# Two deformable convolutions on one core: 64x64 interpolation matmuls for all taps, and a gather table with two pixel rows per entry

**Profiler page.** The page is one execution under the profiler, slowest core; times in us unless marked ns, Lnnn a source line. Parts: engine busy times, 40 slices in busy tenths (PEclk is TensorE's granted clock), DMA queues, the critical chain, the costliest instruction groups (busy, mean ns, idle before and its releaser), DMA issues. The chain is left out here.

```text
span 8662.8 us, 204240 instructions
## 1 busy us (share of the span) xinstructions
PE 6836.2 (79%) x64497; PEld 4399.5 (51%) x64497; DVE 6552.6 (76%) x14322; ACT 4915.5 (57%) x9503; POOL 5298.3 (61%) x6423
## 2 busy tenths in 40 slices
PE   6799889888888888888889776577777777777770
PEld 2488667666666666666666665222222222222220
DVE  7677788888888888888888644577777777777773
ACT  3222188888888888888888411344444444444441
POOL 1100177777777777776777511577777777777770
PEclk8899989999999999999999888788888888888885
DMA  5322287787778787777778688677777777777778
GB/s 220 132 70 71 73 190 179 184 188 174 185 178 189 177 188 177 186 186 175 182 178 183 184 227 220 199 229 232 228 229 231 228 229 231 227 230 231 229 223 320
DMA packets 659711, 1687.67 MB, mean 195 GB/s; under 512 B 77880, under 2 KB 85816, under 8 KB 648512
## 3 DMA queue, kind: packets, MB, share of 16 engines
q1 hardware_dynamic: 404719, 819.38, 38.0%
q0 software_dynamic: 226384, 806.38, 31.7%
q10 hardware_dynamic: 27648, 50.34, 1.6%
HBM read 1425.35 MB, written 250.46 MB: 193 GB/s over the span
## 5 line engine op out<-in xcount | busy, mean ns | idle before, releaser
L1736 POOL DMA_INDIRECT f_got<-table,f_index x2312 | 2276.2, 985 | 745.0 <-issue 731.3
L1813 DVE SCALAR_TENSOR_TENSOR f_samp<-f_got,f_wts,f_samp 128x128 f32<-128x128 f32 x6912 | 1976.4, 348 | 622.9 <-ACT f_samp L1670 460.8
L935 POOL TENSOR_TENSOR s_prodp<-s_prodp 128x384 f32<-128x384 f32 (+1 forms) x2048 | 1494.6, 730 | 834.6 <-DVE s_prodp L1181 621.1
L1012 PEld LDWEIGHTS s_ps_s<-s_fx,s_tent 64*128 64x128 f32 x24576 | 1517.0, 196 | 484.8 <-ACT s_tent L1076 264.7
L1012 PE MATMUL s_ps_s<-s_fx,s_tent 64*128 64x96 f32 x24576 | 1663.6, 286 | 88.0 <-ACT s_tent L1076 52.3
L1071 ACT ACTIVATE s_dist<-s_px,s_jcol 128x512 f32<-128x512 f32 x2304 | 1630.7, 708 | 39.0 <-issue 34.0
L1076 ACT ACTIVATE s_tent<-s_dist 128x512 f32<-128x512 f32 x2304 | 1430.0, 621 | 261.4 <-PE s_ps_s L1017 189.3
L1670 ACT ACTIVATE f_samp<-f_got,f_wts 128x128 f32<-128x128 f32 x2312 | 738.3, 390 | 1208.4 <-DMA f_got<-table,f_index 1173.4
L1181 DVE TENSOR_TENSOR s_prod<-s_ps_s,s_roww 128x768 f32<-128x768 f32 x1280 | 1199.2, 949 | 226.7 <-PE s_ps_s L1012 142.8
L1181 DVE TENSOR_TENSOR s_prodp<-s_ps_s,s_roww 128x768 f32<-128x768 f32 x1024 | 972.2, 949 | 318.1 <-PE s_ps_s L1017 151.1
L1194 DVE TENSOR_REDUCE s_samp<-s_prod 128x128 f32<-128x768 f32 x1280 | 1205.0, 942 | 0.0
(11 more groups left out here) (210 smaller groups left out, 7593.5 us busy)
## 6 DMA issues: line engine op xcount, KB each, us to landing
s_px<-px_pos SPq DMA_DIRECT2D x1152, 512.0 KB, 6.5
table<-n_turned POOLq DMA_DIRECT2D x64, 1024.0 KB, 27.8
f_got<-table,f_index POOLq DMA_INDIRECT x2312, 3.8
o_win<-off SPq DMA_DIRECT2D x66, 330.0 KB, 3.0
f_win<-h SPq DMA_DIRECT2D x65, 330.0 KB, 5.6
s_fx<-fx SPq DMA_DIRECT2D x128, 160.0 KB, 7.4
f_y<-y SPq DMA_DIRECT2D x64, 320.0 KB, 4.3
ym_pos<-o_ym POOLq DMA_DIRECT2D x65, 288.0 KB, 2.4
```

The source lines that it names most:

```text
L935: nc.gpsimd.tensor_tensor(row(to, wide), row(to, wide), row(by, wide), ALU.add).then_inc(add_s, 1)
L1012: ins = nc.tensor.matmul(at(slice(0, C)), tent[own, l % TENTS, t * 128:(t + 1) * 128], fx[own, j, r0:r0 + count, g:g + CPG], start=True, s ...
L1736: pool.indirect_dma_start(got[:, g, t], None, table, bass.IndirectOffsetOnAxis(index[:, j, q:q + 1], 0)).then_inc(got_ld[g], 16)
L1813: ins = nc.vector.scalar_tensor_tensor(out, src, w, out, ALU.mult, ALU.add)
```

**Old kernel.**

| profiled execution | value |
|---|---|
| its own time, us | 8664.62 |
| span, us | 8662.8 |
| TensorE matmul busy | 6836.2 us (79%) |
| VectorE busy | 6552.6 us (76%) |
| GpSimd busy | 5298.3 us (61%) |
| ScalarE busy | 4915.5 us (57%) |
| mean granted TensorE clock | 0.883 of full speed |
| table stores | 64 of 1024 KB, median 27.8 us from issue to landing |

**Task.**

```python
# layer 0: modulated deformable convolution, 8 groups of 16 channels, 9 taps
py = hh + ky + off_y; px = ww + kx + off_x            # one position per group, tap and pixel
val = (v00 * w00 + v01 * w01 + v10 * w10 + v11 * w11) * mask   # bilinear, four corners
out = einsum('bgckhw,ogck->bohw', val, wr) + b
x = x + relu(out) + feat_arm

# layer 1, on _gn(x): a plain deformable convolution beside two convolutions with batch norm
offset = conv3x3(x, w_off, b_off)                      # one position per tap and pixel, all channels alike
sampled = v00*(1-ly)*(1-lx) + v01*(1-ly)*lx + v10*ly*(1-lx) + v11*ly*lx
d_out = einsum('bckhw,ock->bohw', sampled, w_d) + b_d
out = relu(batchnorm(conv3x3(x, w1, b1), g1, beta1))
out = batchnorm(conv3x3(out, w2, b2), g2, beta2)
x = x + relu(d_out + out)
```

**Change tried.** The interpolation now divides every matmul of the usual path into two 64x64 tiles, for all nine taps, with the same source rows for both pixel rows where the tap isn't in the middle row. A table entry holds one column of two pixel rows (1 KB) and entries of neighbouring columns are neighbours in HBM; the gather still brings 2 KB per pixel and tap, which now are two entries, by an index that counts elements. The corner weights are reordered accordingly.

```diff
                         first, count = reach(s, slow)
-                        ky = s // GP // 3 - 1
-                        if not slow and ky == 0:
+                        same = s // GP // 3 == 1
+                        if not slow:
                             pe.sem_inc(spare, 1)
                         for t in range(TILES):
                             for h in range(2):
                                 own = slice(h * W, (h + 1) * W)
                                 at = lambda px: ps_s[px, l % 3, h, t, 0:count * CPG].rearrange("p (r c) -> p r c", c=CPG)
-                                if slow or ky != 0:
-                                    r0 = first + (0 if slow else t)
+                                if slow:
                                     ins = nc.tensor.matmul(at(slice(0, C)), tent[own, l % TENTS, t * 128:(t + 1) * 128],
-                                                           fx[own, j, r0:r0 + count, g:g + CPG], start=True, stop=True)
+                                                           fx[own, j, 0:count, g:g + CPG], start=True, stop=True)
                                     continue
                                 for odd in range(2):
-                                    px, r0 = slice(odd * W, (odd + 1) * W), odd + t
+                                    px, r0 = slice(odd * W, (odd + 1) * W), first + t + (odd if same else 0)
                                     ins = nc.tensor.matmul(at(px), tent[own, l % TENTS, t * 128 + odd * W:t * 128 + (odd + 1) * W],
                                                            fx[own, j, r0:r0 + count, g:g + CPG], start=True, stop=True)
...
+    d["columns"] = nc.dram_tensor("columns", (B * TW * TW + 2, 2, C), F32, kind="Internal").ap()
...
-                    table = d["table"][ds(n, 1)].rearrange("a y x k c -> (a y) x k c")
+                    table = columns_of(n)
                     for y in range(2):
-                        for x in range(2):
-                            for r in range(2):
-                                rows = table[r + 1 - y:r + 1 - y + H].rearrange("(t q) x k c -> q x t k c", q=2)
-                                pool.dma_start(rows[0, 1 - x:1 - x + W, :, 2 * y + x], turned[r * W:(r + 1) * W, j]).then_inc(table_st, 16)
+                        for r in range(2):
+                            rows = table[r + 1 - y:r + 1 - y + H].rearrange("(t q) x k c -> q x t k c", q=2)
+                            pool.dma_start(rows[0, 1:1 + W, :, y], turned[r * W:(r + 1) * W, j]).then_inc(table_st, 16)
...
-            table = d["table"].rearrange("b y x k c -> (b y x) (k c)")
+            table = d["columns"].rearrange("(n x) k c -> n (x k c)", x=2)
...
                     pool.indirect_dma_start(got[:, g, t], None, table,
-                                            bass.IndirectOffsetOnAxis(index[:, j, q:q + 1], 0)).then_inc(got_ld[g], 16)
+                                            bass.IndirectOffsetOnAxis(index[:, j, q:q + 1], 1)).then_inc(got_ld[g], 16)
...
-                lk.link(nc.vector.tensor_scalar(index[:, j], flat[:], base[:, ds(st, 1)], None, ALU.add))
+                lk.link(nc.vector.tensor_scalar(index[:, j], flat[:], base[:, ds(st, 1)], float(2 * C), ALU.add, ALU.mult))
...
-                        ins = nc.vector.tensor_tensor(wts[:, j, 2 * y + x], a[:, 0], b[:, 1], ALU.mult)
+                        ins = nc.vector.tensor_tensor(wts[:, j, 2 * x + y], a[:, 0], b[:, 1], ALU.mult)
```

More of the change, by code:

```diff
@@ L1244, in sem, with columns_of @@
             return keep[-1]
+        def columns_of(n):
+            own = d["columns"][ds(n * TW * TW, TW * TW)]
+            return own.rearrange("(y x) k c -> y x k c", x=TW)
         g_avg, ident = sb("n_gavg", [C, C]), sb("n_ident", [C, C])
         w1, b1 = sb("n_w1", [C, K, C]), sb("n_b1", [C, 1])
-        zeros = sb("n_zeros", [TW, 4 * C])
+        zeros = sb("n_zeros", [TW, 2 * C])
         x1 = sb("n_x1", [C, 2, HW])
@@ L1453, in _ @@
             with pool.Fori(0, B) as n:
-                table = d["table"][ds(n, 1)].rearrange("a y x k c -> (a y) x (k c)")
+                table = columns_of(n).rearrange("y x k c -> y x (k c)")
                 for e in (0, TW - 2, TW - 1):
                     pool.dma_start(table[e], zeros[:]).then_inc(zero_st, 16)
+                for e in (0, TW - 1):
                     pool.dma_start(table[1:TW - 2, e], zeros[0:TW - 3]).then_inc(zero_st, 16)
@@ L1462, in _ @@
                     pool.dma_start(y_rows[64:128, r], zeros[0:64, 0:W]).then_inc(zero_st, 16)
-            pool.wait_ge(zero_st, 16 * 10 * B)
+            pool.dma_start(d["columns"][B * TW * TW:].rearrange("e k c -> e (k c)"), zeros[0:2]).then_inc(zero_st, 16)
+            pool.wait_ge(zero_st, 16 * (9 * B + 1))
             with pool.Fori(0, B // 2) as i:
@@ L1484, in _ @@
                     pool.sem_inc(y1_stored, 1)
-                    pool.wait_ge(table_st, 128 * n + 128)
+                    pool.wait_ge(table_st, 64 * n + 64)
                     pool.sem_inc(turned_free, 1)
```

**After the run.** New time over old: 1.026, so slower.

The changed kernel takes 8862.99 us (median of 4 runs, 8835.59 to 8879.01), 1.026 times the kernel before (95% interval 1.0219 to 1.0300), whose median is now 8634.38 us, with a fourth run. The forecast was slower, 8760 us. The profiled execution of the changed kernel has a span of 8869.3 us, 206.5 us more than the one before.

A forecast was written before the change was run, and what follows sets the result against it. The prediction took TensorE to set the sampling stage's pace, with its instruction stream seeming not to keep up. From 8622 us, +250 for sampling and -100 for the table gave about 8770; it predicted 8760 us, range 8330 to 8930.

The forecast's parts named there:

- That stalls grow with the instructions: Sampling stage: the 1536 converted steps behave like the 768 64x64 ones, each going from 1.14 to 1.37 us on TensorE.
- The sampling term: Sampling stage: converted interpolation steps add about 350 us on TensorE, taken as +250 us because some overlaps its other work.
- The table term: Norm stage: halved table stores remove most of TensorE's 86 us of waits and end about 20 us earlier, -100 us.
- The gathers: Gather stage: 2 KB per pixel and tap, 2312 issues at 985 ns and 731 us of issue stay; no change.
- The other side: Sampling stage: issue stalls don't grow with 64x64 matmuls, saving about 275 us; kernel about 8260 us; chance of faster 0.40.

**Why the prediction was right, and where its size was off.**

**The main cause.** The kernel became slower because TensorE, which sets the pace of the sampling stage, ran out of instructions. Dividing every interpolation matmul into two 64x64 tiles made 24,576 more matmuls, and the instruction queue brought 645 blocks of 16 KB in place of 453. The blocks came late while the 512 KB loads of pixel positions were under way: idle time ahead of the interpolation that is booked as "issue" (a wait for nothing that the profile shows) rose from 316 to 779 us, 746 us of which ended 1 to 2 us after a block had landed, and the sampling stage went from 3777.5 to 4078.2 us. With those loads made a quarter as large and every TensorE instruction kept, the stage took 3536.4 us; with half of the interpolation's instructions and the same columns streamed, 3571.0 us.

**That stalls grow with the instructions: right.** The prediction took the steps that already ran as 64x64 tiles as the model for the others: 0.96 us busy and 0.41 us idle, against 1.08 and 0.06 us, so 1.37 us in place of 1.14 us. All steps now take 2148.4 / 2304 = 0.93 us busy and 850.8 / 2304 = 0.37 us idle, 1.30 us. The idle time that came with the old 64x64 steps belonged for the most part to their instructions and went along to the converted ones. So the mechanism was right and not luck; the direction was still a near thing in the forecast, with a chance of 0.48 for slower against 0.40 for faster.

**The sampling term was too small.** It was sized at +350 us for TensorE and then cut to +250 us, because some of it was thought to overlap TensorE's other work. The stage lost 300.7 us by the profiles; with the table change alone the kernel took 8539.99 us, 323 us less than with both changes, so by the medians the interpolation cost 323 us. The interpolation matmuls themselves lost 2148.4 + 850.8 - 2400.7 - 403.6 = 195 us. The rest of TensorE's work lost too: the output matmuls went from 699.3 busy and 5.6 idle to 735.2 and 45.5 us, and the transposes from 404.2 and 50.6 to 421.2 and 57.0 us (kernel before, then after):

```profile
L988 PE MATMUL s_ps_o<-s_sampt,s_wdcn 128*128 128x512 f32 x1152 | 699.3, 691 | 5.6 <-issue 4.2
...
L979 PE MATMUL s_ps_t<-s_ident,s_samp 128*128 128x128 f32 x2304 | 404.2, 301 | 50.6 <-POOL s_samp L938 35.5 <-issue 10.2 <-DVE s_samp L1194 4.6
```

```profile
L988 PE MATMUL s_ps_o<-s_sampt,s_wdcn 128*128 128x512 f32 x1152 | 735.2, 723 | 45.5 <-issue 44.1
...
L979 PE MATMUL s_ps_t<-s_ident,s_samp 128*128 128x128 f32 x2304 | 421.2, 308 | 57.0 <-issue 37.7
```

Together that is 195 + 76 + 23 = 294 us, nearly the whole loss of the stage: a block can end in front of any instruction, and behind a stop the matmuls can be slower, as after one of 2.98 us, where 32 of them took 1.56 us in place of 0.89 us at a granted clock of 0.50. What was off is thus the step from a group's idle time to the stage: the group was charged too much and its neighbours nothing, and the 100 us taken off for overlap weren't there, as nearly all that TensorE lost was lost by the stage.

**The table term had the right size, in part by luck.** The prediction put the halved table stores at -100 us: 86 us that TensorE lost to results that VectorE held back in the norm stage, most of it, and about 20 us at its end. The stage fell by 92.0 us, and with the table change alone the kernel took 8539.99 us, 0.9879 times the time before. Its parts came out otherwise. Not all of the 86 us went: the waits for results whose stores were late (50.7 us) vanished, those for mixed rows (57.8 us over the whole stage) stayed at 58.7 us. At the end, TensorE's wait for the first taps of the gather stage fell from 81.4 to 50.8 us, 31 us in place of about 20, and the norm stage's own matmuls took 11 us less (400.4 us, then 389.5). Whether the bytes or the number of stores mattered was not separated.

**The gathers were rightly left out.** They cost 985 ns of GpSimd before and after, and the stage took 2968.4 and 2969.2 us, though the entries now start at every 1 KB.

**The other side.** The strongest case for a faster kernel was that stalls don't grow with the matmuls, and that the tiles' shorter busy time then shows, at about 8260 us (its own terms give 8622 - 275 - 100 = 8247). The gain that it counted on was real: busy time fell by 252 us, and with the loads of positions a quarter as large in both kernels, the 64x64 form took 3536.4 us in the stage and the old one 3670.3, 134 us more. Its condition, instructions that arrive in time, isn't met with 512 KB loads in flight. The trace of the kernel before could have told against it: 272 of its 316 us of issue ahead of the interpolation already ended 1 to 2 us after a block of instructions had landed.

**The total.** The prediction gave 8760 us, 138 us above the 8622 us of before; the measured medians, 8634.38 and 8862.99 us, lie 229 us apart. Of the 91 us between, 73 are the sampling term (+250 against 323), 6 the table (-100 against 94 us with the table alone), and 12 were rounded off, as the terms add up to 8772 us.

**What to carry to other kernels.**

When an engine that sets the pace is idle for "issue" in the middle of work whose data is there, count its instructions from stop to stop, and compare with the packets of the instruction queues: a constant count of about one packet means that it waits for its program. Where the trace has the packets, look whether each stop ends a fixed time after one of them landed. Where that holds, more and smaller instructions cost more than their busy time, even where the array works through them faster, and the price depends on the data transfers that are under way when the blocks are due. A change of two parts can hide a gain: here the table alone was worth keeping, 1.2%.

**What the runs showed of the hardware.**

- TensorE's instructions came at 128 bytes for a weight load and its matmul, in packets of 16.4 KB. How late they came depended on data transfers: 779 us of issue with loads of 512 KB, 286 us with 128 KB, with the same 645 packets. TensorE ran on 1 to 2 us after a late packet had landed (median 1.45 us for stops of 1 us or more).
- A stop costs more than itself. After the stop of 2.98 us that ended at 2519.25 us, 32 matmuls took 1.56 us, where 0.89 us is usual. The stretches around it in the changed kernel (busy us of TensorE, weight load, VectorE, ScalarE, GpSimd; granted clock, DMA share, GB/s):

```profile
2508.00:2510.00 2.00, 2.00 (x97) 2.00 (x96) 1.91 (x4) 1.34 (x3) 1.25 (x2) 1.00 0.30 68
2519.30:2520.70 1.40, 1.40 (x32) 1.21 (x32) 0.00 (x0) 0.00 (x0) 1.04 (x3) 0.50 1.07 224
2522.60:2524.60 2.00, 2.00 (x94) 2.00 (x96) 1.03 (x2) 1.06 (x2) 1.64 (x4) 1.00 0.41 136
```

The granted clock is 0.50 (1.2 GHz) behind the stop and 1.00 (2.4 GHz) before it and two microseconds later. VectorE and ScalarE stand still at that point: they had run out of TensorE's results.
